# Latent output projection as three fp16 products, and a re-ordered expert stage

## The chip, the cores and the metric

The kernel runs on one core of one Trainium2 chip. The metric is the device time of one execution in microseconds (us). One change is made to it; what is asked is the time with the change against the time without.

## What is computed

A decoder of two layers on x of shape [128, 64, 128] (128 sequences of 64 tokens, 128 features), each layer an attention, a cross-attention and an expert layer, each with its residual and a layernorm. The change touches two of the six sub-layers, the attention of the second layer (with latent heads of 64) and its expert layer:

```
def _L1_attn_ref(x, Wq, bq, Wk, bk, Wv, bv, Wo, bo, Wc):
    q = (x @ Wq + bq).reshape(Bv, Tv, N_HEAD, HEAD_DIM)
    k = (x @ Wk + bk).reshape(Bv, Tv, N_HEAD, LATENT)
    v = (x @ Wv + bv).reshape(Bv, Tv, N_HEAD, LATENT)
    ...
    y = jnp.einsum('bhts,bshl->bthl', att, v).reshape(Bv, Tv, N_HEAD * LATENT)
    return y @ Wo + bo

def _L1_ffn_ref(x, Wg, ln_scale, ln_bias, W1, b1, W2, b2):
    logits = xt @ Wg.T
    top1 = jnp.argmax(logits, axis=-1)
    ...
    xhat = (xt - mu) * jax.lax.rsqrt(var + LN_EPS)
    def body(y, p):
        h = jax.nn.gelu((xhat * s_e + b_e) @ w1 + bb1, approximate=False)
        out = h @ w2 + bb2
        mask = (top1 == eid)[:, None].astype(out.dtype)
        return (y + mask * out, None)
```

Everything is float32. `y @ Wo` has an inner dimension of 16 x 64 = 1024; there are 8 experts with 32 hidden units.

## The kernel before

The six sub-layers run one after another, each in a function of its own; between them the tokens go through DRAM, and each function has a short preparation block of its own ahead of its main block. A block starts when every engine has ended the one before. Semaphores order the work inside a block, and each engine runs its instructions in the order in which the functions `group` or `step` write them. In the profile the layer's digit is left out of names: `l_attn` is the latent attention, `l_ffn` in the last 170 us is the last expert stage.

`latent_attention` takes the 8192 tokens in 64 tiles of 128, eight to a group; groups 2 to 5 (tiles 16 to 47) are a loop, the others are written out. In tile step t TensorE does: `scores(t)`, in six of eight steps a projection item of the next group (behind the scores where t is odd, at the step's end where it is even), `outputs(t-3)`, the first half of the transposes of the attention output of tile t-2 (`transpose_o(t-2, 0)`), half of the values' projection for t+1, the transposed row maxima, `values(t-1)`, `lower_scores(t)` (the maxima are taken from the scores), `transpose_o(t-2, 1)` and the other half of the values' projection. The transposes go into one PSUM bank, `o_turned`; ScalarE copies it to `oT` (L1995), and `outputs` (L2262) multiplies the eight 128-column pieces of `oT` with the eight of `wo`, float32 on both sides, adding into `y_ps`. VectorE does in step t: `row_max(t)`, `residual(t-3)`, `spread_max(t)` (L2067, L2070), `scale(t-1)` (reciprocals L2081, products L2086), and then the layernorm's statistics of tile t-4. `scores(t+1)` waits for `scale(t-1)`.

`top1_experts` takes the tokens in 16 steps of 512. Per step of 512 tokens (four tiles of 128) TensorE turns x (L2685) and, apart from it, the normalized x (L2692), makes the logits from turned x (L2700) and the hidden units of all experts from turned normalized x (L2727). VectorE finds the best expert (`route`, five small operations) and writes it as one-hot rows; TensorE turns these (L2709) and spreads them to masks over the hidden units (L2718), VectorE multiplies them in (`mask`, L2628), and `outputs` sums two products with `w2` (L2738) and one of the one-hot rows with the bias `b2` (L2739). GpSimd makes the layernorm's scale factors from the moments, those of the inputs (`inner_rstd`, L2500 and L2502) and those of the outputs, and normalizes the outputs (`layernorm`, L2507, L2511, L2517). Its order in step s is `inner_rstd(s+2)`, `layernorm(s-1)`.

A note for reading: a float32 product shows as two rows of TensorE, a 16-bit one as one.

## Time and profile before

| | |
|---|---|
| median of three runs | 1808.29 us (1806.16 to 1816.42) |
| profiled execution | 1803.87 us, its span 1802.2 us |
| mean granted TensorE clock | 0.876 |
| TensorE busy | 1351.5 us (75%) |
| VectorE busy | 1106.6 us (61%) |
| ScalarE busy | 686.9 us (38%) |
| GpSimd busy | 530.7 us (29%) |
| latent stage, first to last tile step | 763 to 1282 us |
| last expert stage, main block | 1637 to 1799 us |

The shares are means over six stages with different limits; the two stages of the change have to be read apart. In the rows below PE is TensorE (PEld its weight loads), DVE VectorE, ACT ScalarE, POOL GpSimd, SP the engine that issues DMAs. A matmul's end is modelled, so what counts is the time from the start of one to the start of the next.

### The profile page before, as it was taken

How to read it: one execution, taken by the hardware profiler on the slowest of the kernel's cores; microseconds unless marked ns; L12 is line 12 of the kernel's file. 1: busy time of each engine (PE TensorE's matmuls, PEld its weight loads, DVE VectorE, ACT ScalarE, POOL GpSimd, SP SyncE). 2: the span in 40 equal slices, each digit the busy share in tenths (PEclk: the TensorE clock that was granted, in tenths of full speed). 3: DMA queues.
4: the chain of work that ended last, by engine and by line, in shares of the span. 5: the costliest groups of instructions: out<-in, count | busy, mean ns of one | idle time of the engine just before them, and what ended most of it. 6: DMA issues, size and time to landing. Idle time of an engine off the chain costs nothing. (4 is left out here: it accounts for less than half of the span.)

```text
span 1802.2 us, 43054 instructions
## 1 busy us (share of the span) xinstructions
PE 1351.5 (75%) x16284; PEld 950.8 (53%) x16469; DVE 1106.6 (61%) x2895; ACT 686.9 (38%) x1042; POOL 530.7 (29%) x571
## 2 busy tenths in 40 slices
PE   2898468878846463599999899999466777645997
PEld 1666334545526452357766666676334545423665
DVE  5888536677756832256666566665436777754775
ACT  1333146555521020144444444444146556522331
POOL 4577600243253112000221022021200342241665
PEclk9999779999975555699999999999779999976998
DMA  1122335455534501220221221120235555422221
GB/s 47 48 79 72 84 79 125 113 147 153 110 100 126 167 12 56 59 58 21 67 61 39 48 60 43 32 60 13 57 84 117 144 143 137 113 87 65 87 88 59
DMA packets 204946, 146.78 MB, mean 81 GB/s; under 512 B 18724, under 2 KB 177667, under 8 KB 204772
## 3 DMA queue, kind: packets, MB, share of 16 engines
q1 hardware_dynamic: 162660, 122.45, 27.1%
q10 hardware_dynamic: 41600, 20.97, 4.1%
q8 instruction: 131, 2.15, 0.5%
q0 software_dynamic: 512, 0.85, 0.2%
q14 instruction: 43, 0.35, 0.1%
HBM read 70.51 MB, written 26.74 MB: 54 GB/s over the span
## 5 line engine op out<-in xcount | busy, mean ns | idle before, releaser
L538 DVE TRANSPOSE_TENSOR_REDUCE l_xattn_mt<-l_xattn_score 128x32 f32<-128x1024 f32 x128 | 159.0, 1242 | 102.1 <-PE l_xattn_score L692 100.7
L479 ACT ACTIVATE l_xattn_prob<-l_xattn_score 128x1024 f32<-128x1024 f32 x128 | 131.0, 1024 | 183.9 <-PE l_xattn_score L707 183.9
L1995 ACT ACTIVATE l_attn_oT<-l_attn_o_turned 128x512 f32<-128x512 f32 x128 | 76.1, 594 | 164.6 <-PE l_attn_o_turned L2251 164.6
L2262 PE MATMUL l_attn_extra<-l_attn_wo,l_attn_oT 128*128 128x128 f32 x1024 | 129.2, 279 | 2.5 <-ACT l_attn_oT L1995 1.9
L2262 PEld LDWEIGHTS l_attn_extra<-l_attn_wo,l_attn_oT 128*128 128x128 f32 x1024 | 120.3, 192 | 13.4 <-issue 8.1
L2058 DVE TRANSPOSE_TENSOR_REDUCE l_attn_mt<-l_attn_score 128x32 f32<-128x1024 f32 x64 | 80.0, 1250 | 73.6 <-PE l_attn_score L2196 73.6
L1940 POOL TENSOR_SCALAR l_attn_var_eps<-l_attn_mv 128x8 f32<-128x8 f32 x8 | 2.0, 250 | 404.4 <-DVE l_attn_mv L2109 404.4
L692 PE MATMUL l_xattn_score<-q_st,k_st 128*64 128x256 f16 x1024 | 86.8, 295 | 34.4 <-DMA k_st<-l_xattn_k_lo 25.1
L415 POOL TENSOR_SCALAR l_xattn_var_eps<-l_xattn_mv 128x8 f32<-128x8 f32 x16 | 9.8, 610 | 321.2 <-DVE l_xattn_mv L584 321.2
L2004 ACT ACTIVATE l_attn_prob<-l_attn_score 128x1024 f32<-128x1024 f32 x64 | 65.6, 1024 | 96.6 <-PE l_attn_score L2213 96.6
L549 DVE TENSOR_TENSOR l_xattn_lower<-l_xattn_mc,neg_own 64x1024 bf16<-64x1024 bf16 x128 | 96.8, 756 | 4.4
L707 PE MATMUL l_xattn_score<-l_xattn_lower,of_own 128*128 128x512 bf16 x193 | 67.6, 407 | 39.6 <-DVE l_xattn_lower L549 34.7
L423 POOL TENSOR_SCALAR l_xattn_y<-l_xattn_y,l_xattn_mv,l_xattn_rstd 128x128 f32<-128x128 f32 x112 | 96.1, 872 | 2.6 <-POOL l_xattn_rstd L417 2.6
L722 PE MATMUL l_xattn_av_ps<-l_xattn_prob,l_xattn_v_st 128*32 128x64 f32 x4096 | 89.4, 226 | 3.0 <-ACT l_xattn_prob L479 2.6
L692 PEld LDWEIGHTS l_xattn_score<-q_st,k_st 128*64 128x64 f16 x1024 | 48.9, 114 | 71.4 <-issue 51.6
L1988 ACT ACTIVATE l_attn_v<-l_attn_bank 128x512 f32<-128x512 f32 x128 | 76.9, 600 | 22.3 <-PE l_attn_bank L2181 19.3
L408 POOL TENSOR_TENSOR l_xattn_x_res<-l_xattn_x_res,l_xattn_bo_all 128x1024 f32<-128x1024 f32 x16 | 38.3, 2391 | 156.0 <-DMA l_xattn_x_res<-after_l_attn 155.7
L2251 PE MATMUL l_attn_o_turned<-ident,l_attn_o 128*128 128x128 f32 x512 | 76.9, 273 | 0.8 <-ACT l_attn_oT L1995 0.8
L722 PEld LDWEIGHTS l_xattn_av_ps<-l_xattn_prob,l_xattn_v_st 128*32 128x32 f32 x4096 | 69.7, 112 | 11.0 <-ACT l_xattn_prob L479 6.5
L2224 PE MATMUL l_attn_score<-l_attn_v,l_attn_prob 64*64 64x65 f32 x3584 | 74.1, 223 | 0.0
L493 ACT ACTIVATE l_xattn_av<-l_xattn_av_ps 128x256 f32<-128x256 f32 x128 | 49.2, 385 | 64.6 <-PE l_xattn_av_ps L722 62.8
L2086 DVE TENSOR_TENSOR l_attn_o<-l_attn_score,l_attn_recip 128x448 f32<-128x448 f32 x128 | 73.2, 614 | 0.0
(358 smaller groups left out, 3273.0 us busy)
## 6 DMA issues: line engine op xcount, KB each, us to landing
q_st<-l_xattn_q_hi SPq DMA_DIRECT2D x128, 64.0 KB
k_st<-l_xattn_k_hi SPq DMA_DIRECT2D x32, 256.0 KB, 5.4
l_xattn_num<-l_xattn_av SPq DMA_DIRECT2D x32, 256.0 KB, 6.1
l_xattn_x_res<-after_l_attn ACTq DMA_DIRECT2D x16, 512.0 KB, 4.0
l_xattn_rec<-l_xattn_recs SPq DMA_DIRECT2D x64, 128.0 KB
after_l_xattn<-l_xattn_y SPq DMA_DIRECT2D x16, 512.0 KB, 6.8
l_ffn_x<-after_l_xattn SPq DMA_DIRECT2D x32, 256.0 KB, 2.8
l_xattn_x<-after_l_attn ACTq DMA_DIRECT2D x12, 512.0 KB, 4.5
```

The source lines that it names most:

```text
L423: nc.gpsimd.tensor_scalar(y[:, t, :], y[:, t, :], mv[:, t, 0:1], rstd[:, t:t + 1], ALU.subtract, ALU.mult).then_inc(ln_done, 1)
L479: nc.scalar.activation(prob[:, t2, :], score[t2][:, :, :].rearrange("p a c -> p (a c)"), ACT.Exp)\
L538: nc.vector.tensor_reduce(mt[:, :], score[t2][:, :, :].rearrange("p a (c q) -> p (a c) q", q=32), AX.X, ALU.max, apply_transpose=True).the ...
L549: nc.vector.tensor_tensor(lower[0:64, t2, :, :], mc[:, :].unsqueeze(1).to_broadcast([64, 32, 32]), c.neg_own[0:64, :, :], ALU.mult).then_i ...
L692: ins = nc.tensor.matmul(s[64 * b:64 * b + 64, f // 2, 256 * (f % 2):256 * (f % 2) + 256], k_st[:, u, f, tok], q_st[:, u, f, :, tok], star ...
L722: ins = nc.tensor.matmul(av_ps[32 * qd:32 * qd + 32, j, :], v_st[:, u, r, h, :], prob[:, r % 2, S * h:S * h + S], start=True, stop=True)
L1988: nc.scalar.activation(v_sb[:, slot, 8 * k:8 * k + 8, 0:LATENT], bank[k][:, :].rearrange("p (h d) -> p h d", d=LATENT), ACT.Copy).then_inc ...
L1995: nc.scalar.activation(oT[:, :, :].rearrange("p (h c) q -> p h c q", h=2)[:, :, 2 * k:2 * k + 2, :], o_turned[:, :].rearrange("p (h c q) - ...
L2058: nc.vector.tensor_reduce(mt[:, :], score[t2][:, :, :].rearrange("p a (c q) -> p (a c) q", q=32), AX.X, ALU.max, apply_transpose=True).the ...
L2224: return nc.tensor.matmul(out[64 * half:64 * half + 64, :], prob[own, t2, 8 * half + j, :], v_sb[own, slot, 8 * half + j, :], start=True, ...
L2251: ins = nc.tensor.transpose(turned_to[:, :, m // 2, b, :], o_sb[:, t2, b, h:h + 2, :].rearrange("p h d -> p (h d)"), c.ident[:, :])
L2262: ins = nc.tensor.matmul(y_ps, oT[:, m, :], wo[:, m, :], start=(m == 0), stop=(m == WO_CHUNKS - 1))
```

## The change

In the latent stage the weight `wo` is split in the preparation into an fp16 part and the fp16 rest (`wo_s`). ScalarE's copy of the turned output is written as fp16 (`oT_hi`), a new VectorE operation `low_oT` subtracts it from PSUM and writes the rest (`oT_lo`), and `outputs` makes three fp16 products for each of the eight pieces (high x high, high x low, low x high). `transpose_o` now waits for `low_oT` before it writes the bank again.

In the expert stage x itself is not turned any more: logits are made from turned normalized x. The bias `b2` is split into three bf16 parts that are stacked in 24 rows, and the one-hot rows are written three times side by side, so that one bf16 product gives the bias; the one-hot rows are copied once, straight to bf16. VectorE's step is put in another order, the copy of the one-hot rows moves from ahead of ScalarE's gelu to behind it, and `turn_x_hat` moves ahead of `masks` on TensorE.

```diff
-        wo = sb("wo", [P, WO_CHUNKS, P])
+        wo_s = sb("wo_s", [P, 2, WO_CHUNKS, P], F16)
...
+                    nc.vector.tensor_copy(wo_s[:, 0, :, :], wo).then_inc(w_high, 1)
...
+                    nc.vector.tensor_tensor(wo_s[:, 1, :, :], wo, wo_s[:, 0, :, :], ALU.subtract).then_inc(w_high, 1)
...
+            def low_oT(t, k):
+                dve.wait_ge(ot_hi_ok, 2 * t + k + 1)
+                nc.vector.tensor_tensor(oT_lo[:, :, :].rearrange("p (h c) q -> p h c q", h=2)[:, :, 2 * k:2 * k + 2, :], o_turned[:, :].rearrange("p (h c q) -> p h c q", h=2, c=2),
+                                        oT_hi[:, :, :].rearrange("p (h c) q -> p h c q", h=2)[:, :, 2 * k:2 * k + 2, :], ALU.subtract)\
+                  .then_inc(ot_lo_ok, 1)
...
-                    pe.wait_ge(ot_sb, 2 * t + k)
+                    pe.wait_ge(ot_lo_ok, 2 * t + k)
...
-                    ins = nc.tensor.matmul(y_ps, oT[:, m, :], wo[:, m, :], start=(m == 0), stop=(m == WO_CHUNKS - 1))
+                    nc.tensor.matmul(y_ps, o_hi, wo_s[:, 0, m, :], start=(m == 0), stop=False)
+                    nc.tensor.matmul(y_ps, o_hi, wo_s[:, 1, m, :], start=False, stop=False)
+                    ins = nc.tensor.matmul(y_ps, o_lo, wo_s[:, 0, m, :], start=False, stop=(m == WO_CHUNKS - 1))
...
-        hot = sb("hot", [32, 2, HALF * P])
-        hot_b = sb("hot_b", [32, HALF * P], BF16)
+        hot = sb("hot", [32, 2, HALF * P], BF16)
...
-                sp.dma_start(b2[0:EXPERTS, :], w["b2"]).then_inc(w_loaded, DMA)
+                for k in range(3):
+                    sp.dma_start(b2_rows[EXPERTS * k:EXPERTS * k + EXPERTS, k, :], w["b2"]).then_inc(w_loaded, DMA)
...
+                nc.vector.tensor_copy(b2_part[0][:, :, :], b2_rows[:, :, :]).then_inc(b2_split, 1)
...
+                nc.vector.tensor_tensor(b2[:, :], b2_part[1][:, 0, :], b2_part[2][:, 2, :], ALU.add).then_inc(b2_split, 1)
...
             def step(s):
-                if s.after(1).live(STEPS):
-                    copy_xT(s.after(1))
                 if s.live(STEPS):
+                    gelu(s)
                     copy_hot(s)
-                    gelu(s)
...
             def logits(m):
-                pe.wait_ge(xT_sb, m.n + 1)
+                pe.wait_ge(xhT_sb, m.n + 1)
```

Three places show how the order moves. The first is VectorE in a tile step of the latent stage without a projection item, before and then with the change.

```order
L2067 TENSOR_REDUCE l_attn_mc<-l_attn_extra 64x32
L2070 TENSOR_TENSOR l_attn_lower<-l_attn_mc,neg_own 64x1024
L2081 RECIPROCAL l_attn_recip<-l_attn_extra 128x2
L2081 RECIPROCAL l_attn_recip<-l_attn_score 128x7 x2
L2086 TENSOR_TENSOR l_attn_o<-l_attn_extra,l_attn_recip 128x2x64
L2086 TENSOR_TENSOR l_attn_o<-l_attn_score,l_attn_recip 128x448 x2
L2101 BN_STATS l_attn_stats<-l_attn_y 128x6
```

```order
L2070 TENSOR_REDUCE l_attn_mc<-l_attn_extra 64x32
L2073 TENSOR_TENSOR l_attn_lower<-l_attn_mc,neg_own 64x1024
L2095 TENSOR_TENSOR l_attn_oT_lo<-l_attn_o_turned,l_attn_oT_hi 128x2x256
L2084 RECIPROCAL l_attn_recip<-l_attn_extra 128x2
L2084 RECIPROCAL l_attn_recip<-l_attn_score 128x7 x2
L2089 TENSOR_TENSOR l_attn_o<-l_attn_extra,l_attn_recip 128x2x64
L2089 TENSOR_TENSOR l_attn_o<-l_attn_score,l_attn_recip 128x448 x2
L2095 TENSOR_TENSOR l_attn_oT_lo<-l_attn_o_turned,l_attn_oT_hi 128x2x256
```

One subtraction (L2095) now stands between the lowering mask and the reciprocals, the other behind the scaling.

The second is VectorE in a full step of the expert stage: `x_hat` is the normalized input, `mv_in` the moments of the inputs, `mv` those of the outputs. Before, and then with the change:

```order
L2620 CAST l_ffn_hot_b<-l_ffn_hot 32x512
L2593 TENSOR_SCALAR l_ffn_x_hat<-l_ffn_x,l_ffn_mv_in,l_ffn_in_scale 128x128 x4
L2635 TENSOR_TENSOR l_ffn_y<-l_ffn_y_ps,l_ffn_x_res 128x512
L2628 TENSOR_TENSOR l_ffn_own<-l_ffn_hid,l_ffn_m_ps 128x512 x2
L2601 TENSOR_REDUCE l_ffn_top<-l_ffn_l_ps 128x4
L2603 TENSOR_TENSOR l_ffn_is_top<-l_ffn_l_ps,l_ffn_top 128x32
L2606 TENSOR_TENSOR l_ffn_is_top<-l_ffn_is_top,l_ffn_rank 128x32
L2609 TENSOR_REDUCE l_ffn_best<-l_ffn_is_top 128x4
L2613 TENSOR_TENSOR l_ffn_one_hot<-l_ffn_rank,l_ffn_best 128x4x8
L2576 BN_STATS l_ffn_stats_in<-l_ffn_x 128x6 x4
L2583 BN_AGGR l_ffn_mv_in<-l_ffn_stats_in 128x2 x4
L2643 BN_STATS l_ffn_stats<-l_ffn_y 128x6 x4
```

```order
L2610 BN_STATS l_ffn_stats_in<-l_ffn_x 128x6 x4
L2617 BN_AGGR l_ffn_mv_in<-l_ffn_stats_in 128x2 x4
L2666 TENSOR_TENSOR l_ffn_y<-l_ffn_y_ps,l_ffn_x_res 128x512
L2659 TENSOR_TENSOR l_ffn_own<-l_ffn_hid,l_ffn_m_ps 128x512 x2
L2635 TENSOR_REDUCE l_ffn_top<-l_ffn_l_ps 128x4
L2637 TENSOR_TENSOR l_ffn_is_top<-l_ffn_l_ps,l_ffn_top 128x32
L2640 TENSOR_TENSOR l_ffn_is_top<-l_ffn_is_top,l_ffn_rank 128x32
L2643 TENSOR_REDUCE l_ffn_best<-l_ffn_is_top 128x4
L2648 TENSOR_TENSOR l_ffn_one_hot<-l_ffn_rank,l_ffn_best 128x4x24
L2627 TENSOR_SCALAR l_ffn_x_hat<-l_ffn_x,l_ffn_mv_in,l_ffn_in_scale 128x128 x4
L2674 BN_STATS l_ffn_stats<-l_ffn_y 128x6 x4
L2681 BN_AGGR l_ffn_mv<-l_ffn_stats 128x2 x4
```

The cast is gone, the inputs' moments moved from behind the routing to the front, and the normalization from the front to between the routing and the outputs' moments; it is now that of step s+2, whose moments are made in the same step, and no longer that of s+1.

The third is TensorE in the expert stage from the last output product of a step on, before and then with the change.

```order
L2739 MATMUL l_ffn_y_ps<-l_ffn_b,l_ffn_hot 128x128
L2718 MATMUL l_ffn_m_ps<-l_ffn_hot_b,l_ffn_spread 128x512 x2
L2692 MATMUL l_ffn_turned<-ident,l_ffn_x_hat 128x128 x4
L2700 MATMUL l_ffn_l_ps<-l_ffn_gate_cols,l_ffn_xT 128x8 x4
L2685 MATMUL l_ffn_turned<-ident,l_ffn_x 128x128 x4
L2727 MATMUL l_ffn_h_ps<-l_ffn_xhT,l_ffn_w_s 128x512 x2
```

```order
L2761 MATMUL l_ffn_y_ps<-l_ffn_b,l_ffn_hot 128x128
L2714 MATMUL l_ffn_turned<-ident,l_ffn_x_hat 128x128 x4
L2740 MATMUL l_ffn_m_ps<-l_ffn_hot,l_ffn_spread 128x512 x2
L2722 MATMUL l_ffn_l_ps<-l_ffn_gate_cols,l_ffn_xhT 128x8 x4
L2749 MATMUL l_ffn_h_ps<-l_ffn_xhT,l_ffn_w_s 128x512 x2
```

The transposes of x are gone, those of normalized x stand ahead of the masks, and only the masks stand between them and the logits that read their copy.

## Rows read from the trace of the kernel before

**Rows 1.** Table of windows, middle of both stages: busy us per engine, granted clock, DMA.
```profile
820.00:1240.00 420.00, 397.69 (x5866) 288.68 (x5917) 259.29 (x667) 189.55 (x299) 64.30 (x72) 1.00 0.21 46
1660.00:1762.00 102.00, 102.00 (x575) 70.53 (x575) 74.48 (x325) 32.72 (x56) 64.56 (x88) 0.97 0.28 83
```
**Rows 2.** Time line of a latent tile step outside the loop: start, length, engine, line.
```profile
1241.89 2.05 PE L2262 MATMUL l_attn_extra<-l_attn_wo,l_attn_oT 128*128 128x128 f32 x16
1243.78 0.60 PE L2251 MATMUL l_attn_o_turned<-ident,l_attn_o 128*128 128x128 f32 x4
1244.22 0.38 PE L2179 MATMUL l_attn_bank<-l_attn_wv_s,l_attn_xT_hi 128*128 128x512 f16 x1
1244.43 0.38 PE L2180 MATMUL l_attn_bank<-l_attn_wv_s,l_attn_xT_hi 128*128 128x512 f16 x1
...
1245.56 0.68 DVE L2070 TENSOR_TENSOR l_attn_lower<-l_attn_mc,neg_own 64x1024 bf16<-64x1024 bf16 x1
...
1246.64 0.17 DVE L2081 RECIPROCAL l_attn_recip<-l_attn_extra 128x2 f32<-128x2 f32 x1 [0.39 <-PE l_attn_extra L2224]
...
1248.42 0.60 PE L2191 MATMUL l_attn_score<-causal,ident_b 128*128 128x512 bf16 x2 [0.20 <-DVE l_attn_o L2086]
```
**Rows 3.** Time line, tile steps in the loop.
```profile
1042.57 0.59 PE L2191 MATMUL l_attn_score<-causal,ident_b 128*128 128x512 bf16 x2
...
1047.88 0.68 DVE L2070 TENSOR_TENSOR l_attn_lower<-l_attn_mc,neg_own 64x1024 bf16<-64x1024 bf16 x1
...
1049.14 0.17 DVE L2081 RECIPROCAL l_attn_recip<-l_attn_extra 128x2 f32<-128x2 f32 x1 [0.58 <-PE l_attn_extra L2224]
```
**Rows 4.** Groups by line, 820 to 1240 us: busy us, mean ns, idle before.
```profile
L2262 PEld LDWEIGHTS l_attn_extra<-l_attn_wo,l_attn_oT 128*128 128x128 f32 x832 | 97.8, 192 | 8.5 <-issue 6.7
...
L2179 PEld LDWEIGHTS l_attn_bank<-l_attn_wv_s,l_attn_xT_hi 128*128 128x128 f16 x105 | 10.3, 98 | 0.0
...
L2044 DVE TENSOR_TENSOR l_attn_xT_lo<-l_attn_bank,l_attn_xT_hi 128x512 f16<-128x512 f32 x12 | 8.0, 666 | 0.0
```
**Rows 5.** Time line of TensorE in an expert step.
```profile
1699.92 0.71 PE L2738 MATMUL l_ffn_y_ps<-l_ffn_w,l_ffn_own 128*128 128x128 f32 x4
1700.57 0.48 PE L2739 MATMUL l_ffn_y_ps<-l_ffn_b,l_ffn_hot 32*128 32x128 f32 x2
1700.98 0.71 PE L2738 MATMUL l_ffn_y_ps<-l_ffn_w,l_ffn_own 128*128 128x128 f32 x4
```
**Rows 6.** Time line of GpSimd and VectorE, expert stage; last, L2511 by line.
```profile
1638.90 0.24 POOL L2500 TENSOR_SCALAR l_ffn_in_var<-l_ffn_mv_in 128x4 f32<-128x4 f32 x1 [6.73 <-DVE l_ffn_mv_in L2583]
...
1640.41 1.12 DVE L2593 TENSOR_SCALAR l_ffn_x_hat<-l_ffn_x,l_ffn_mv_in,l_ffn_in_scale 128x128 f32<-128x128 f32 x4 [1.72 <-POOL l_ffn_in_scale L2502]
...
1708.90 0.84 DVE L2643 BATCH_NORM_STATS2 l_ffn_stats<-l_ffn_y 128x6 f32<-128x128 f32 x4
1710.09 0.38 DVE L2650 BATCH_NORM_AGGREGATE l_ffn_mv<-l_ffn_stats 128x2 f32<-128x6 f32 x4 [0.35 <-DVE l_ffn_stats L2643]
...
1781.91 0.23 POOL L2507 TENSOR_SCALAR l_ffn_var_eps<-l_ffn_mv 128x4 f32<-128x4 f32 x1 [2.90 <-DVE l_ffn_mv L2650]
...
1783.48 3.13 POOL L2517 TENSOR_SCALAR l_ffn_y<-l_ffn_y,l_ffn_mv,l_ffn_rstd 128x128 f32<-128x128 f32 x4 [0.21 <-POOL l_ffn_rstd L2511]
...
L2511 POOL TENSOR_TENSOR l_ffn_rstd<-l_ffn_var_eps,l_ffn_neg_half x16: 1037/1129/1440, 1667.2 to 1796.5; 128x4 f32<-128x4 f32 x16
```
**Rows 7.** Time line: preparation of the latent stage, first work of the expert stage.
```profile
736.85 0.68 DVE L1845 CAST l_attn_wv_s<-l_attn_o 128x1024 f16<-128x1024 f32 x1
...
1637.30 1.09 PE L2685 MATMUL l_ffn_turned<-ident,l_ffn_x 128*128 128x128 f32 x4 [0.55 <-PEq L2394]
```
**Rows 8.** Time line: VectorE's first and 13th moments, the stage's last work.
```profile
1666.25 0.38 DVE L2650 BATCH_NORM_AGGREGATE l_ffn_mv<-l_ffn_stats 128x2 f32<-128x6 f32 x4
...
1773.72 0.38 DVE L2650 BATCH_NORM_AGGREGATE l_ffn_mv<-l_ffn_stats 128x2 f32<-128x6 f32 x4 [0.27 <-DVE l_ffn_stats L2643]
...
1797.56 1.12 DVE L2675 TENSOR_SCALAR l_ffn_y<-l_ffn_y,l_ffn_mv,l_ffn_rstd 128x128 f32<-128x128 f32 x4 [1.59 <-POOL l_ffn_rstd L2511]
```

## What was predicted

> **What bounds the kernel now.** I read the table of windows first, because the change touches two stages that do not overlap: the latent attention stage (its 64 tile steps run from 763 to 1282 us) and the last stage, the experts (1637 to 1799 us). It shows TensorE busy for 397.7 of 420 us in the middle of the first and for all of 102 us in the second, at a granted clock of 1.00 and 0.97 [rows 1]. So TensorE sets the pace now, and the question in each stage is what is late next once TensorE has less to do. For that I read the time lines.
>
> In a latent tile step, the output projection takes 1241.89 to 1243.78, that is 1.89 us for eight float32 products, each seen as two rows [rows 2]. VectorE scales the attention output of the tile before, and the next scores wait for it: 0.20 us of TensorE's idle time at 1248.42 [rows 2]. VectorE has a gap just ahead of that scaling: the lowering mask ends at 1245.56 + 0.68 = 1246.24, the reciprocal starts at 1246.64 [rows 2]. In the looped part of the stage (tiles 16 to 47) the gap is wider, 1048.56 to 1049.14 [rows 3]. Where a step ends in a projection item, TensorE does not wait: scores follow the item at 1042.57 [rows 3].
>
> In an expert step, the projection of one 128-token tile is four rows of w2 (1699.92 to 1700.57, 0.65 us) and two rows of the bias (to 1700.98, 0.41 us), four times a step [rows 5].
>
> **Latent stage, what TensorE gains.** Eight float32 products become 24 in fp16. The trace has no run of 128-column fp16 products that change weights each time. Lower bound: a 512-column fp16 product takes 1244.43 - 1244.22 = 0.215 us, so 128 columns take 0.054. Upper bound: an fp16 load of 128 columns has a row of 98 ns [rows 4], and if none of it is hidden a product costs 0.098. Nearest is the float32 chain itself: its loads have rows of 192 ns [rows 4] and yet its products follow each other every 1.89/16 = 0.118, so 0.61 of a load's row; 0.61 x 98 = 0.060 at most, and the moving side says 0.054. I take 0.056, plus 0.10 for the first: 24 x 0.056 + 0.10 = 1.44 us. Gain 0.45 a tile, 64 x 0.45 = 28.8 us.
>
> **Latent stage, what VectorE gives back.** Two subtractions low_oT, PSUM to fp16, 512 columns: the like of xT_lo, 0.67 us each [rows 4]. The one for k=0 stands between the lowering mask and the scaling. Outside the loop it would end at 1246.24 + 0.05 + 0.67 = 1246.96, less the 0.05 by which such rows overlap, so the scaling starts 0.28 late and the scores wait that much longer. In the loop it ends at 1049.28 against 1049.14, 0.14 late. After an item at the step's end (12 tiles in the loop, 9 outside) TensorE has some 0.14 of slack: 0 in the loop, 0.14 outside. Sum: 20 x 0.14 + 9 x 0.14 + 23 x 0.28 = 10.5 us. The second subtraction, behind the scaling, is hidden by the next scores (1.1 us on TensorE); queued behind it are the statistics and the row maximum, which has to wait for those scores anyway. TensorE's second group of transposes now waits for the first subtraction, about 0.1 us later than today, but in front of a wait it has anyway. ScalarE's two copies only change type. At the end of the stage nothing overlaps: the last four hand-overs get a subtraction each, 4 x 0.67, and one of them stands behind a scaling, in all 3.3 us. In the preparation VectorE's last work gets a cast (0.68 us for the same 1024 columns, [rows 7]) and a subtraction (twice a 0.67 one, less overlap: 1.2): 1.9 us, all exposed, because the next block starts when VectorE is done. Latent stage: -28.8 + 10.5 + 3.3 + 1.9 = -13.1 us.
>
> **Expert stage, TensorE.** A step starts every 8.66 us. Four transposes of x go (0.44 us as in rows 2 from 1243.78 to 1244.22, with the change of source about 0.6), and the bias becomes one 16-bit product of 0.054 plus the same change of array shape, so about 0.14 instead of 0.41: 4 x 0.27 = 1.1 us. That leaves 7.0. Logits now wait for ScalarE's copy of the turned, normalized x, with only the mask products between: some 0.4 us of waiting. TensorE alone would allow 7.4 us a step.
>
> **Expert stage, the new ring.** VectorE's order is turned round: the statistics of the inputs two steps on come first, their normalization after routing, and the moments of the output last. GpSimd's order is unchanged: scale factors of the inputs, then the output's layernorm. This closes a ring that was open before: moments(s-1) release layernorm(s-1) on GpSimd; behind it stand the scale factors for s+3; VectorE waits for them before it normalizes; and moments(s) stand behind that. Before, the normalization used factors finished a step earlier. One turn from rows: 0.19 us to wake GpSimd; its layernorm from 1781.91 to 1783.48 + 3.13 = 1786.61, 4.70; the scale factors from 1638.90 until VectorE starts at 1640.41, 1.51; the normalization 1.11, less 0.08 of overlap; statistics and moments from 1708.90 to 1710.09 + 0.38 = 1710.47, 1.57 [rows 6]. Sum 9.00 us. The power on GpSimd took 1.04 us in that layernorm, but its median is 1.13 and its longest 1.44 [rows 6]; I add 0.2 and take 9.2, bounds 9.0 and 9.6. That is longer than 7.4 and longer than today's 8.66: the ring binds, and TensorE's gain of 1.3 us a step is not cashed.
>
> The ring turns 12 times, from moments(0) to moments(12), because no inputs are left to normalize after step 13. Today those 12 steps end at 1666.25 + 0.38 = 1666.63 and 1773.72 + 0.38 = 1774.10, 107.5 us apart [rows 8], with two of them stretched by a gated clock (the 0.97 of rows 1); then 12 x 9.2 = 110.4: +2.9. From the stage's start to moments(0) it is 29.3 us today; one TensorE pass fewer at its head, but the same chain of normalizing, turning and hidden products: 28.5, -0.8. From moments(12) to the end of the stage today 1797.56 + 1.12 - 1774.10 = 24.6 [rows 8]; then residual, mask and routing 3.1, one-hot turn 0.5, outputs(14) 3.15, masks 0.5, residual and mask 1.7, outputs(15) 3.15 at full clock (5.7 at half), residual and moments 2.4, GpSimd 2.3, last normalization 1.1: 17.9 to 20.4, so 19.2, -5.4. In the preparation two more small loads and seven VectorE operations that split the bias stand on the way to the block's end: TensorE starts at 1637.30 today, 0.3 us after VectorE has ended [rows 7]; two issues of 0.3 and about 2.4 us of short dependent operations: +3.1. Expert stage: 2.9 - 0.8 - 5.4 + 3.1 = -0.2 us.
>
> **Sum.** -13.1 - 0.2 = -13.3 us. The profiled execution took 1803.87 us (its span is 1802.2), so 1790.6. It lies 4.4 us under the median of the runs shown, 1808.29, from which the sum gives 1795.0. I forecast 1793 us.
>
> **Rivals.** A: the fp16 products cost more than 0.056. Place: the 24 products of L2262's successor, on the path of every tile. With loads fully exposed (0.098) a projection takes 2.45 us, 1.01 over my value: +65 us, 1858. The change breaks even where a projection takes 1.44 + 13.3/64 = 1.65 us, at 0.065 us a product. For it: no row shows such a chain. Against it: 192 ns loads are already hidden to 0.118. The Trainium skill, page TensorE: Matmul & The Clock Gate, section Back-to-back issue gap, speaks for this rival: a stream of load and matmul pairs runs at about 81 ns per product of 128 columns. By that a projection takes 24 x 0.081 + 0.10 = 2.04 us, 0.6 over my value, and the kernel 1793 + 38 = 1831 us. No run here shows it so far. Chance 0.10.
>
> B: VectorE becomes the bound of the latent stage. In an odd tile it has 1.3 us more on top of about 6.2, and item subtractions, residual and masks stand in one queue; a delay of 0.3 us a tile beyond mine takes the whole latent gain: 1803 to 1812 us. For it: VectorE's share rises from 259 of 420 us [rows 1] by 52 x 1.34 = 70 to 78%. Against: its queue waits today ahead of the row maximum. Chance 0.20.
>
> C: the ring does not bind, GpSimd hides its work, and TensorE's 7.4 us set the step: 12 x 1.8 = 21.6 us less, 1771. Chance 0.07; the queues' order speaks against it.
>
> D: TensorE, idle for a fifth of each expert step, loses its full clock more often. At half clock its step is near 14 us. Today the two gated steps in the ring's stretch cost 107.5 - 12 x 8.66 = 3.6 us together; a few such stretches, longer since the engine idles, add 5 to 15 us: 1798 to 1808. Chance 0.08.
>
> **Chances.** Forecast 0.55, its own range 1784 to 1801. The range over all: C and A stay out (0.17), so it runs from 1780 to 1814. A measurement of this kernel can tell about 0.5%, 9 us, from no change: faster than 1799 is my forecast but for its upper end, and C: 0.60; within 0.5% B, D and that end: 0.28; slower A and a little of B: 0.12.
>
> **What would show it.** Right: the fp16 projection takes near 1.44 us a tile, steps outside the loop near 7.45 and scores' waits grow to about 0.5 us; in the expert stage the step is 9.2 us, VectorE's idle time ahead of the normalization is put down to GpSimd's scale factors and is about 2 us a step, and TensorE has gaps. Wrong: fp16 products every 0.08 us; a row maximum that starts later than 1.2 us after the scores; expert steps at or under 8 us; a granted clock well under 1 in the middle of the expert stage.

## The result, and the profile after

| | before | with the change |
|---|---|---|
| median | 1811.22 us (1806.16 to 1816.42, four runs) | 1788.98 us (1777.29 to 1794.66, four runs) |
| ratio | | 0.9885, 95% interval 0.9850 to 0.9919 |
| same kernel once more, beside the experiments | 1808.90 us | 1785.42 us, ratio 0.9856 (0.9833 to 0.9879) |
| profiled execution | 1803.87 us, span 1802.2 | 1794.66 us, span 1792.9 |

The kernel became faster by 1.2 to 1.4%. The two profiled executions differ by only 9 us, but stages that the change does not touch took 10.7 us longer in the second: the latent stage starts at 716.97 us instead of 711.78, and the cross-attention behind it took 347.95 us instead of 342.4 (343.5 in the repeated run of the changed kernel). So I compare the two stages by themselves, each from the first VectorE row of its preparation to its last row:

| stage | before | after | difference | predicted |
|---|---|---|---|---|
| latent: preparation up to the first scores | 51.4 | 53.0 | +1.6 | +1.9 |
| latent: 63 steps, scores to scores | 500.5 | 477.7 | -22.8 | -18.3 |
| latent: last scores to the end | 25.1 | 27.5 | +2.4 | +3.3 |
| expert: start to the first moments | 35.5 | 35.4 | -0.1 | +2.3 |
| expert: 12 turns of the ring | 107.5 | 111.0 | +3.5 | +2.9 |
| expert: rest | 24.6 | 19.95 | -4.6 | -5.4 |
| sum | | | -20.0 | -13.3 |

The table of windows, as in [rows 1], with the change:

```profile
820.00:1240.00 420.00, 404.24 (x6623) 271.49 (x6622) 339.14 (x813) 198.38 (x312) 73.38 (x82) 1.00 0.21 47
1660.00:1762.00 102.00, 96.75 (x480) 59.00 (x479) 69.78 (x313) 27.46 (x45) 62.78 (x89) 0.88 0.28 83
```

VectorE went from 259 to 339 us of the 420 in the latent window, 81%. In the expert window TensorE has idle time and its granted clock is down from 0.97 to 0.88. The time line of a latent step outside the loop answers to [rows 2] (first TensorE, then VectorE; of the 24 products the first three of this step and the first of the next stand here):

```profile
1219.95 0.23 PE L2282 MATMUL l_attn_extra<-l_attn_wo_s,l_attn_oT_hi 128*128 128x128 f16 x1
1220.01 0.22 PE L2283 MATMUL l_attn_extra<-l_attn_wo_s,l_attn_oT_hi 128*128 128x128 f16 x1
1220.07 0.22 PE L2284 MATMUL l_attn_extra<-l_attn_wo_s,l_attn_oT_lo 128*128 128x128 f16 x1
...
1221.30 0.61 PE L2269 MATMUL l_attn_o_turned<-ident,l_attn_o 128*128 128x128 f32 x4
...
1226.07 0.60 PE L2209 MATMUL l_attn_score<-causal,ident_b 128*128 128x512 bf16 x2 [0.27 <-DVE l_attn_o L2089]
...
1227.16 0.23 PE L2282 MATMUL l_attn_extra<-l_attn_wo_s,l_attn_oT_hi 128*128 128x128 f16 x1
```

```profile
1222.84 0.22 DVE L2070 TENSOR_REDUCE l_attn_mc<-l_attn_extra 64x32 bf16<-64x64 f32 x1 [1.05 <-PE l_attn_extra L2224]
1223.09 0.68 DVE L2073 TENSOR_TENSOR l_attn_lower<-l_attn_mc,neg_own 64x1024 bf16<-64x1024 bf16 x1
1223.70 0.68 DVE L2095 TENSOR_TENSOR l_attn_oT_lo<-l_attn_o_turned,l_attn_oT_hi 128x512 f16<-128x512 f32 x1
1224.30 0.15 DVE L2084 RECIPROCAL l_attn_recip<-l_attn_extra 128x2 f32<-128x2 f32 x1
...
1226.25 0.69 DVE L2095 TENSOR_TENSOR l_attn_oT_lo<-l_attn_o_turned,l_attn_oT_hi 128x512 f16<-128x512 f32 x1 [0.24 <-ACT l_attn_oT_hi L1998]
```

The projection takes 1219.95 to 1221.30, 1.35 us instead of 1.89: 24 products of 0.056 us and nothing for the first. From the mask's start to the reciprocals it is 1.21 us, against 1.08 before ([rows 2]). In the loop it was 1.26 before ([rows 3]) and is 1.26 now (1073.34 to 1074.60). So the first subtraction costs the scaling 0.13 us outside the loop and nothing inside. Steps without an item fell from 7.62 to 7.21 us outside the loop and from 7.82 to 7.29 in it.

In the expert stage the ring is to be seen on GpSimd and VectorE, one turn from moments to moments (answers to [rows 6]):

```profile
1676.58 0.38 DVE L2681 BATCH_NORM_AGGREGATE l_ffn_mv<-l_ffn_stats 128x2 f32<-128x6 f32 x4 [0.34 <-DVE l_ffn_stats L2674]
...
1683.56 1.12 DVE L2627 TENSOR_SCALAR l_ffn_x_hat<-l_ffn_x,l_ffn_mv_in,l_ffn_in_scale 128x128 f32<-128x128 f32 x4 [1.67 <-POOL l_ffn_in_scale L2543]
1684.59 0.86 DVE L2674 BATCH_NORM_STATS2 l_ffn_stats<-l_ffn_y 128x6 f32<-128x128 f32 x4
1685.81 0.38 DVE L2681 BATCH_NORM_AGGREGATE l_ffn_mv<-l_ffn_stats 128x2 f32<-128x6 f32 x4 [0.36 <-DVE l_ffn_stats L2674]
```

```profile
1677.17 0.23 POOL L2548 TENSOR_SCALAR l_ffn_var_eps<-l_ffn_mv 128x4 f32<-128x4 f32 x1 [3.08 <-DVE l_ffn_mv L2681]
1677.56 1.04 POOL L2552 TENSOR_TENSOR l_ffn_rstd<-l_ffn_var_eps,l_ffn_neg_half 128x4 f32<-128x4 f32 x1 [0.17 <-POOL l_ffn_var_eps L2548]
1678.81 3.15 POOL L2558 TENSOR_SCALAR l_ffn_y<-l_ffn_y,l_ffn_mv,l_ffn_rstd 128x128 f32<-128x128 f32 x4 [0.22 <-POOL l_ffn_rstd L2552]
1681.93 0.23 POOL L2541 TENSOR_SCALAR l_ffn_in_var<-l_ffn_mv_in 128x4 f32<-128x4 f32 x1
1682.25 1.04 POOL L2543 TENSOR_TENSOR l_ffn_in_scale<-l_ffn_in_var,l_ffn_neg_half 128x4 f32<-128x4 f32 x1
```

Moments end at 1676.96; GpSimd starts 0.21 later, needs 4.76 us to its next item (1677.17 to 1681.93), 1.63 more pass until VectorE normalizes, then 1.03 and 1.60: 9.23 us, ending at 1686.19. All twelve turns lie between 9.14 and 9.31. Each engine waits for the other in turn, GpSimd 3.1 us and VectorE 1.7, and neither is near full: GpSimd is busy for 62.78 and VectorE for 69.78 of the 102 us. The waits over 1660 to 1770 us (total, times, longest):

```profile
POOL l_ffn_var_eps L2548 <- DVE l_ffn_mv L2681: 37.1, 12, 3.1
...
DVE l_ffn_x_hat L2627 <- POOL l_ffn_in_scale L2543: 20.5, 12, 2.3
```

TensorE looks like the bound here, 96.75 of 102 us busy, and is not. Part of that is time stretched by the clock. Two steps of its time line:

```profile
1679.79 3.60 PE L2749 MATMUL l_ffn_h_ps<-l_ffn_xhT,l_ffn_w_s 128*128 128x512 f32 x4
...
1689.18 1.96 PE L2749 MATMUL l_ffn_h_ps<-l_ffn_xhT,l_ffn_w_s 128*128 128x512 f32 x4
```

The same hidden products take 1.96 us at full clock and 3.60 at half. Up to 1715 us a step of 7.75 us mostly alternates with one of 9.44 that has a stretch of half clock in it. That is some 8.6 us on the average, less than the ring's 9.25. So TensorE catches up with VectorE's work, waits (1.95 us for the one-hot rows at 1718.98), and loses the difference in two steps of 11.00 and 10.84 us around 1724.

### The profile page after: what moved, and what is told of

The parts are those of the page before. It is cut to its first block and busy times, and to the rows that moved or that the text cites. A ratio compares the mean times of both kernels' runs of the same rounds, so it can differ in the third digit from the quotient of the medians.

```text
span 1792.9 us, 44128 instructions
## 1 busy us (share of the span) xinstructions
PE 1359.2 (76%) x16853; PEld 901.3 (50%) x16853; DVE 1183.1 (66%) x3016; ACT 679.0 (38%) x1026; POOL 528.2 (29%) x571
## 5 line engine op out<-in xcount | busy, mean ns | idle before, releaser
L1998 ACT ACTIVATE l_attn_oT_hi<-l_attn_o_turned 128x512 f16<-128x512 f32 x128 | 76.1, 594 | 140.9 <-PE l_attn_o_turned L2269 140.9
L707 PE MATMUL l_xattn_score<-l_xattn_lower,of_own 128*128 128x512 bf16 x256 | 85.1, 417 | 24.1 <-DVE l_xattn_lower L549 23.1
L2095 DVE TENSOR_TENSOR l_attn_oT_lo<-l_attn_o_turned,l_attn_oT_hi 128x512 f16<-128x512 f32 x128 | 87.5, 684 | 14.7 <-ACT l_attn_oT_hi L1998 14.7
L2282 PE MATMUL l_attn_extra<-l_attn_wo_s,l_attn_oT_hi 128*128 128x128 f16 x512 | 91.6, 223 | 5.3 <-DVE l_attn_oT_lo L2095 5.3
L2283 PE MATMUL l_attn_extra<-l_attn_wo_s,l_attn_oT_hi 128*128 128x128 f16 x512 | 91.2, 222 | 0.0
L2284 PE MATMUL l_attn_extra<-l_attn_wo_s,l_attn_oT_lo 128*128 128x128 f16 x512 | 91.2, 222 | 0.0
```

Of the source, the lines that this page charges most:

```text
L707: ins = nc.tensor.matmul(score[t2][:, half, :], c.of_own[:, :], lower[:, t2, 16 * half:16 * half + 16, :].rearrange("p a q -> p (a q)"), s ...
L2095: nc.vector.tensor_tensor(oT_lo[:, :, :].rearrange("p (h c) q -> p h c q", h=2)[:, :, 2 * k:2 * k + 2, :], o_turned[:, :].rearrange("p (h ...
L2282: nc.tensor.matmul(y_ps, o_hi, wo_s[:, 0, m, :], start=(m == 0), stop=False)
L2283: nc.tensor.matmul(y_ps, o_hi, wo_s[:, 1, m, :], start=False, stop=False)
L2284: ins = nc.tensor.matmul(y_ps, o_lo, wo_s[:, 0, m, :], start=False, stop=(m == WO_CHUNKS - 1))
```

## The experiments

My theory: the latent gain comes from the shorter projection, which lies on a chain through TensorE and VectorE in every tile; the expert part is worth nothing because the ring gives back what TensorE saves. Rivals: VectorE's queue bounds the latent stage; TensorE with its clock bounds the expert stage. First each part alone, and two edits of the ring. Ratios are to the kernel before, run beside each group of four experiments (medians 1809.48, 1808.71 and 1808.90 us). Where a difference of times is said to be from the changed kernel, it is from its first median, 1788.98; from its second (e12) it is 3.6 us more.

**e1, the latent part alone.**

> The kernel before with the latent part of the change alone (fp16 projection, split Wo, low_oT). Theory (the two parts are independent, as the two traces' stage times say): the latent stage falls from 576.9 to about 558 us, the expert stage stays at 167.5 us, in all -18.7 us against the kernel before. Rival (the expert part carries a share of the gain that the stage times hide, because unchanged stages moved by 5 us either way between the two profiled executions): this kernel gains 10 us or less.

Measured: 1787.35 us, ratio 0.9886 (0.9858 to 0.9913). Latent stage 556.5 us, 20.4 less than before; expert stage 168.1. Nearly the whole gain is the latent part's.

**e2, the expert part alone.**

> The kernel before with the expert part of the change alone. Theory (the ring between VectorE and GpSimd gives back what TensorE saves): expert stage 166 us against 167.5, moments(0) to moments(12) 12 x 9.25 = 111 us against 107.5, so -1 us in all, no difference that can be told. Rival (TensorE's saving of 1.3 us a step is cashed): -12 us or more.

Measured: 1805.84 us, ratio 0.9976 (0.9958 to 0.9995), 3.6 us by the medians. The 12 turns took 111.5 us. In this profiled execution the stage took 170.8 us, since the full clock came late at its head. The product of the two ratios, 0.9862, lies between the two that the whole change gave: the parts add up, and the expert part is worth 0.05 to 0.4%.

**e3, the ring opened.**

```diff
-                if s.after(2).live(STEPS):
-                    normalise_inputs(s.after(2))
                 if s.after(-1).live(STEPS):
                     moments(s.after(-1))
+                if s.after(2).live(STEPS):
+                    normalise_inputs(s.after(2))
```

> The changed kernel with the last two items of VectorE's expert step swapped: the output's moments ahead of the inputs' normalization. Ring theory: the loop moments, layernorm, scale factors, normalization, moments now spans two steps (4.7 + 1.5 + 1.1 + the next step's statistics, residual, masks, routing and moments of about 6.1 = 13.4 us, 6.7 a step), so TensorE sets the step at about 7.7 us: moments(0) to moments(12) fall from 111.0 to about 93 us, the kernel by 18 us against the changed one. Rival 1 (TensorE is the bound, its rows fill 96 of 100 us of that stretch and its clock is what costs): turns stay at 9 us or more and the time within 4 us of the changed kernel. Rival 2 (the gate falls on gaps that the ring makes): clock returns to 0.97 or more in that stretch and steps to 7.4 us, -22 us.

Measured: 1774.91 us, ratio 0.9792 (0.9766 to 0.9818). The 12 turns take 96.3 us instead of 111.0, ten of them 7.55 to 8.04 us; the other two, 9.37 and 9.58, have TensorE at half clock in them. I had expected 93 us, and 18 us off the changed kernel's time; it is 14.1. VectorE's rows:

```profile
1700.01 0.38 DVE L2681 BATCH_NORM_AGGREGATE l_ffn_mv<-l_ffn_stats 128x2 f32<-128x6 f32 x4 [0.35 <-DVE l_ffn_stats L2674]
1700.36 1.12 DVE L2627 TENSOR_SCALAR l_ffn_x_hat<-l_ffn_x,l_ffn_mv_in,l_ffn_in_scale 128x128 f32<-128x128 f32 x4
...
1704.31 1.28 DVE L2659 TENSOR_TENSOR l_ffn_own<-l_ffn_hid,l_ffn_m_ps 128x512 f32<-128x512 f32 x2 [0.43 <-PE l_ffn_m_ps L2740]
...
1707.80 0.38 DVE L2681 BATCH_NORM_AGGREGATE l_ffn_mv<-l_ffn_stats 128x2 f32<-128x6 f32 x4 [0.36 <-DVE l_ffn_stats L2674]
```

The wait ahead of the normalization is gone; VectorE now waits for TensorE. Rival 1 falls. Of rival 2 the clock's part is true, 0.97 in 1660 to 1760 us; the step of 7.4 us was not reached, it is 7.7.

**e4, one more power of 4 columns on GpSimd per step, ahead of the scale factors.**

> The changed kernel with one more power of 4 columns on GpSimd ahead of the scale factors of each step (its result goes to a spare tile). Ring theory: each turn grows by one such row, 1.06 us, from 9.25 to 10.3 us, and the kernel by 12 to 15 us. Rival (TensorE or its clock sets the step): GpSimd is busy 12.8 of 20 us and takes it in its idle time, turn and time unchanged within 3 us.

Measured: 1800.29 us, ratio 0.9957 (0.9938 to 0.9976), 11.3 us over the changed kernel. Turns of 10.12 to 10.29, together 122.9 us, 11.9 more. The additional row and the wait:

```profile
1697.22 1.04 POOL L2544 TENSOR_TENSOR l_ffn_in_spare<-l_ffn_in_var,l_ffn_neg_half 128x4 f32<-128x4 f32 x1
1698.23 1.01 POOL L2545 TENSOR_TENSOR l_ffn_in_scale<-l_ffn_in_var,l_ffn_neg_half 128x4 f32<-128x4 f32 x1
```

```profile
1699.51 1.11 DVE L2629 TENSOR_SCALAR l_ffn_x_hat<-l_ffn_x,l_ffn_mv_in,l_ffn_in_scale 128x128 f32<-128x128 f32 x4 [2.73 <-POOL l_ffn_in_scale L2545]
```

GpSimd is busy for 62% of that stretch in the changed kernel, and yet passes on every microsecond. With e3 this shows the ring: made longer it costs its length, opened it no longer sets the turn.

**e9, e3 with the additional power of e4.**

> The kernel of e3 (moments first) with the additional power on GpSimd of e4. Ring theory: over two steps the loop is 13.4 + 1.06 = 14.5 us, 7.2 a step, still under TensorE's 7.7, so the time is that of e3 (1774.9 us) within 3 us. Rival (GpSimd's work itself, not the closed ring, costs): +11 us as in e4, 1786.

Measured: 1781.12 us, ratio 0.9826 (0.9801 to 0.9851), 6.2 over e3, more than expected. The 12 turns took 99.7 us, 3.4 more than in e3, where e4 added 11.9; four long turns (9.31 to 9.69) instead of two have the half clock in them, at 1.7 us each, which is those 3.4. What made the half clock come twice more is open; e11 below, open as well and without the additional power, has three such turns (9.25 to 9.74). The remaining difference lies outside the expert stage: the latent stage, the same code, took 563.8 us against 558.5. The trace bears the ring out; the medians alone would leave the rival open.

**e5, two products instead of three.**

```diff
-                    nc.tensor.matmul(y_ps, o_hi, wo_s[:, 1, m, :], start=False, stop=False)
```

> The changed kernel without the product of the high part of the latent output with the low part of Wo: 16 fp16 products a tile instead of 24 (this leaves out a part of the result). Theory (a tile step is one chain through TensorE and VectorE, and the projection lies on it in every tile): 8 x 0.056 = 0.45 us less a tile, in items' tiles as well, 64 x 0.45 = 29 us less than the changed kernel. Rival (rival B of the prediction, VectorE's queue sets the latent stage's step): the wait for the row maxima shrinks from the side of TensorE only, under half of it arrives, 0 to -12 us.

Measured: 1764.79 us, ratio 0.9761 (0.9718 to 0.9803), 24 us under the changed kernel's first median, 21 under its second. Steps without an item fell from 7.21 to 6.77 and from 7.29 to 6.84: the full 0.45. But the profiled latent stage fell only by 14.9: in six steps with r = 5 (r is the tile's place in its group of eight, counted from 0; here with an item) it rose from 8.12 to 8.8 or 8.9. VectorE, and GpSimd at the same time:

```profile
1164.84 2.09 DVE L2073 TENSOR_TENSOR l_attn_lower<-l_attn_mc,neg_own 64x1024 bf16<-64x1024 bf16 x1
```

```profile
1163.89 2.50 POOL L1937 TENSOR_TENSOR l_attn_x_res<-l_attn_x_res,l_attn_bo_all 128x512 f32<-128x512 f32 x2
```

The mask takes 2.09 us instead of 0.68 and ends 0.54 after GpSimd's additions; more on it in the last section. Steps with r = 1, whose item stands behind the scores, fell only by 0.14 to 0.16 us, those with r = 3 by 0.16 to 0.35. VectorE has more to do there: one such step (from 1083.68 us in the changed kernel) has it busy for 6.87 of 7.77 us, the step ahead of it 5.73 of 7.29. So in these tiles, 13 of 64, the rival is right in part. The step in which the loop starts anew rose from 9.88 to 11.13 us. Behind the stage's first three steps, nearly all others show the full 0.44 or 0.45.

**e7, the first subtraction twice.**

> The changed kernel with the first subtraction, low_oT(t - 2, 0), done twice (the first time into a spare tile). Theory of one chain: 0.6 us more between mask and scaling, less 0.14 us of slack in the loop: 32 x 0.46 + 31 x 0.6 = 33 us more, steps of about 7.8 us. Rival (VectorE has slack, TensorE alone sets the step; its share was 81%): under 10 us more.

Measured: 1820.28 us, ratio 1.0065 (1.0041 to 1.0089); the 63 steps took 509.75 us, 32.0 more. Steps without an item take 7.81, 0.60 more outside the loop and 0.52 in it. So 0.45 us from TensorE and 0.60 us of VectorE both count, outside the loop in full, in one and the same step: neither engine is the bound, the chain through both is.

**e8, the second subtraction twice.**

> The changed kernel with the second subtraction, low_oT(t - 2, 1), done twice. By the prediction that one is hidden by the next scores: the row maximum starts up to 0.6 us later, but TensorE has 1.35 us of projection, transposes and values ahead of the transposes of the maxima, and VectorE waits there 1.05 us. So 0 in even tiles, and in the 21 tiles with items, where VectorE has two subtractions and a residual between row maximum and mask, up to 0.6 us: 0 to +13 us, likeliest +8. Rival (VectorE is the bound everywhere): +38 us.

Measured: 1812.49 us, ratio 1.0017 (0.9994 to 1.0041), 23.5 over the changed kernel; my expectation of 8, at most 13, missed. Plain steps outside the loop took about 7.64. TensorE shows why:

```profile
1233.76 0.63 PE L2217 MATMUL l_attn_score<-q_st,k_st 128*64 128x256 f16 x8
1234.75 0.23 PE L2285 MATMUL l_attn_extra<-l_attn_wo_s,l_attn_oT_hi 128*128 128x128 f16 x1 [0.36 <-DVE l_attn_oT_lo L2098]
```

I had looked at the row maximum, which is queued behind the subtraction, and not at the projection, which waits for the subtraction itself. In the changed kernel the subtraction ends at 1226.94 and the projection starts at 1227.16: the cover is 0.22 us, so 0.6 more leaves some 0.4 bare.

**e10, e8 with the products that read the high part first.**

```diff
-                pe.wait_ge(ot_lo_ok, 2 * t + 2)
+                pe.wait_ge(ot_hi_ok, 2 * t + 2)
...
+                pe.wait_ge(ot_lo_ok, 2 * t + 2)
+                for m in range(WO_CHUNKS):
+                    o_lo = oT_lo[:, m, :]
```

> The kernel of e8 (second subtraction twice) with the projection's order changed: the 16 products that read the high part first, and only then the wait for the low part and the 8 products that read it. In e8 the projection waited for low_oT(k=1), which ended 0.3 us after the scores (waits of 11.8 + 8.1 us at the first product in the stretch 820 to 1240). Theory: with 0.9 us of products ahead of that wait it is covered again; plain steps return from 7.64 to 7.2 us, item tiles stay; the time falls from 1812 to about 1797 us. Rival (VectorE's later row maximum is what costs in e8): steps stay at 7.6 us, 1812.

Measured: 1794.88 us, ratio 0.9908 (0.9883 to 0.9933); plain steps are back at 7.21. The 16 products ahead of the wait cover the subtraction, which confirms the reading of e8. Steps with r = 5 take 8.90 us instead of 8.12; the last section has their masks.

**e6, the first subtraction ahead of the mask.**

> The changed kernel with low_oT(t - 2, 0) moved ahead of the lowering mask, into VectorE's wait for the transposed row maxima (1.05 us of idle time there outside the loop). ScalarE's copy ends at 1222.54, the maxima come at 1222.82. Theory (each microsecond of VectorE between the maxima and the scaling counts): the subtraction ends 0.4 us after the maxima come, so mask +0.4 and scaling -0.2 us outside the loop: between -0.2 and +0.1 us a tile, in all -10 to +5 us, likeliest -5. Rival (only TensorE counts): no difference.

Measured: 1798.41 us, ratio 0.9944 (0.9922 to 0.9966), 9.4 slower than the changed kernel: outside what I expected. Waits over 820 to 1240 us:

```profile
DVE l_attn_oT_lo L2095 <- ACT l_attn_oT_hi L1998: 42.1, 93, 0.8
...
DVE l_attn_recip L2084 <- PE l_attn_extra L2242: 23.1, 54, 1.5
```

The spread of the maxima (`mc`) moved with the mask, and in the code `values` waits for it ahead of its last heads. So the values came some 0.2 us later, and the reciprocals, which I had counted 0.2 us earlier, waited for them. The wait for `oT_hi` only stands in place of the changed kernel's wait for the maxima (45.6 us in the same stretch). Plain steps: 7.32 and 7.51 us.

**e11, a faster kernel:** e3 with the high products first, with b2's rows loaded from ScalarE's queue, and with the split of b2 moved behind the first statistics of the loop.

> The kernel of e3 with three more edits: the high products of the latent projection first (as in e10), b2's three rows loaded from ScalarE's queue, and the split of b2 moved out of the preparation into VectorE's waits at the head of the expert loop. Expected: latent stage 558.5 us as in e3 or up to 2 us less (the waits for low_oT in item tiles, 2.2 us in the changed kernel); preparation of the expert stage from 9.1 to about 5.9 us; stage 154.8 to about 152 us; the kernel 3 to 5 us under e3, near 1771. Rival (the head of the stage waits for VectorE anyway): no difference from e3.

Measured: 1770.38 us, ratio 0.9782 (0.9760 to 0.9804), on a chip on which the changed kernel had 0.9856. From e3, 0.9792 (0.9766 to 0.9818), the ratio can't tell it; what the three further edits gave is read from the stages. Preparation of the expert stage 6.2 us instead of 8.9, stage 152.7; latent stage 554.2, of which 3.6 us are gained at the end of the stage, where nothing covers the last subtraction. There the last projection starts in the changed kernel, and then in e11, so:

```profile
1266.63 0.28 PE L2282 MATMUL l_attn_extra<-l_attn_wo_s,l_attn_oT_hi 128*128 128x128 f16 x1 [1.42 <-DVE l_attn_oT_lo L2095]
```

```profile
1261.64 0.23 PE L2281 MATMUL l_attn_extra<-l_attn_wo_s,l_attn_oT_hi 128*128 128x128 f16 x1 [0.69 <-ACT l_attn_oT_hi L1998]
```

**e12, the changed kernel once more.**

> The changed kernel itself once more, beside the others on one chip. Expected: ratio 0.9885 to the kernel before as measured (0.985 to 0.992), latent stage 558 us, 12 turns of 9.25 us in the expert stage, whatever the unchanged stages do from one execution to the next.

Measured: 1785.42 us, ratio 0.9856 (0.9833 to 0.9879); latent stage 558.2 us, turns of 9.14 to 9.31.

## Why the prediction was right, and where it was off

**The time.** Forecast 1793 us, measured 1789 and 1785. The sum was -13.3 us, the two stages gave -20.0. That the first profiled execution, 1794.66 us, is so near the forecast is chance: the unchanged stages took 10.7 us more in it. Luck is also in the 1793 itself: from the median of all four runs of the kernel before, 1811.22, the sum gives 1797.9, 9 us too much. The forecast was set between 1795.0, from the median then known, and 1790.6, from the lower profiled execution, and that hid part of what the sum missed.

**The opening reading** took TensorE, busy for 397.7 of 420 us, as what sets the pace of the latent stage. It was too simple: a step of the changed kernel is a chain through TensorE and VectorE (e5, e7), and before the change, too, the scores waited 0.20 us for VectorE's scaling ([rows 2]).

**The latent gain, mis-sized.** The term was 24 x 0.056 + 0.10 = 1.44 us, gain 0.45. The pace of 0.056 was right, to the third digit; the 0.10 for the first product is not there. Gain 0.54 a tile, 64 x 0.09 = 5.8 us more than predicted: this term is most of the miss. Loads of 99 ns, fully hidden, stand behind the pace:

```profile
L2282 PEld LDWEIGHTS l_attn_extra<-l_attn_wo_s,l_attn_oT_hi 128*128 128x128 f16 x416 | 41.0, 99 | 8.9 <-issue 5.3 <-DVE l_attn_oT_lo L2095 2.2
```

Rival A is out. The Trainium skill, page TensorE: Matmul & The Clock Gate, section Back-to-back issue gap, states about 81 ns per product of 128 columns in a stream of loads and matmuls, from which 1831 us had followed. The traces do not agree for these pairs, and the measurement decides: 0.056 us a product in 62 of the changed kernel's 64 tiles, 0.105 in the two at half clock. The same section's formula for isolated products, 128/2.4 + 2.5 = 56 ns, is what this stream shows at full clock.

**VectorE's delay of the scaling.** Predicted 0.28 us outside the loop and 0.14 inside, measured 0.13 and 0: the rows overlap at both hand-overs, and I had counted an overlap at one and a gap at the other. The mechanism is shown by e7. That the sum of 10.5 us was nearly what was lost is luck: 63 x 0.54 = 34.0 gained less 22.8 seen is 11.2, but it went to other places. Item tiles, whose steps fell by 0.05 to 0.5 us, took some 6.5 of it (1.6 of that in six longer masks, see the last section), steps without an item 2.1, and the first tile behind the loop's turn, 7.82 to 8.86 us, 1.6. So the predicted signs in the profile, a step near 7.45 and scores waiting 0.5 us, were wrong: 7.21 and 0.27. That the second subtraction is hidden was right, with a cover of only 0.22 us that I had not worked out (e8).

**Rival B**, VectorE as the bound, had a true core: a time that VectorE adds counts, outside the loop in full (e7). It did not decide, because what the change adds there mostly fell into gaps. In tiles with an item behind the scores VectorE is close to being the bound (e5).

**The expert stage.** The ring was forecast at 9.2 us a turn and took 9.25; the parts were 0.21, 4.76, 1.63, 1.03 and 1.60 against 0.19, 4.70, 1.51, 1.03 and 1.57. The 0.2 that I had added for a slower power was wrong in its reason, the power took 1.04 us; the scale factors took 0.12 more. Preparation +3.1 was right: 5.85 to 8.92 us. The head was underrated: with its preparation it came out at -0.1 instead of +2.3, but that stretch is 35.4 and 36.1 us in two executions of the same kernel. That the ring is the cause is shown by e3, e4 and e9. Rival C, 1771 us, is what the change would have given with the ring open: e3 had 1774.9.

**Rival D**, the clock: it did fall, 0.88 in the window of 102 us, and it cost the changed kernel next to nothing, since the ring ran at 9.25 us through full and half clock alike. In e6, e7, e8 and e10, whose expert stage is the same code, one turn of twelve took 9.95 to 10.01 us. It stands behind 13.7 us at half clock; the longest such stretch in the changed kernel's ring is 10.2 us. A lower clock costs once the ring is open: two of e3's twelve turns took about 9.5 us instead of 7.7.

## What to carry to other kernels

When an order of instructions is turned round, write down the loop of who releases whom through all queues, add up its rows and divide by the number of steps that it spans: that number, not any engine's busy share, was the step time here, and swapping two items made the loop span two steps and gave 10 to 14 us. A step in which two engines hand over to each other has no single bound: what each adds on the chain counts in full, and what is hidden is hidden by a cover that should be worked out in numbers. When a product of several parts is accumulated, put the parts whose operands are ready first ahead of the wait.

## What the runs showed of the hardware that I had not expected

**VectorE's mask waits for GpSimd's additions.** The lowering mask, two bf16 inputs from SBUF, normally takes 0.68 us. In the changed kernel six of 64 took 0.95, in e5 six took 2.00 to 2.09, in e10 six took 1.53 to 1.62; each of these overlaps a row of GpSimd's L1937 (an addition of two SBUF inputs, 1.27 us each), and ends 0.54 to 0.56 us after one of them. In e8 six took 0.80 to 0.91. In e7 none overlaps and none takes over 0.74. The Trainium skill, page SBUF — State Buffer, section Who interferes with whom, states that a VectorE instruction with two SBUF inputs contends with a GpSimd instruction that reads SBUF, and that the later one waits for the whole instruction; where the mask met one addition, the traces agree. In two things they do not, and there the measurement decides. In e5 the mask (from 1164.84) also waited through the second addition, which began only at 1165.12; in e12 that went the other way:

```profile
934.09 2.94 POOL L1937 TENSOR_TENSOR l_attn_x_res<-l_attn_x_res,l_attn_bo_all 128x512 f32<-128x512 f32 x2 [1.28 <-DMA l_attn_x_res<-after_l_ffn]
934.86 1.04 DVE L2073 TENSOR_TENSOR l_attn_lower<-l_attn_mc,neg_own 64x1024 bf16<-64x1024 bf16 x1
```

The mask waited for the first addition alone, and the second took 1.71 us instead of 1.27; what decides which of the two goes first is open. And, the second thing, seven masks of the changed kernel that started during a GpSimd row with one SBUF tensor as input (L1951) took 0.68 us as usual. No run was made for this alone, so it rests on the coincidence in these traces. It would explain why shortening TensorE's part by 0.45 us made a tile 0.7 to 0.8 us longer: the mask moved into the additions.

**The clock went down with TensorE's idle time.** Over 1660 to 1760 us, busy time of TensorE and granted clock, of e1, e3 and e4:

```profile
1660.00:1760.00 100.00, 100.00 (x569) 69.05 (x567) 74.03 (x329) 32.45 (x56) 67.59 (x93) 0.98 0.29 84
```

```profile
1660.00:1760.00 100.00, 96.49 (x522) 60.14 (x522) 74.47 (x324) 29.46 (x49) 69.31 (x98) 0.97 0.30 90
```

```profile
1660.00:1760.00 100.00, 89.18 (x408) 53.99 (x406) 61.33 (x275) 24.45 (x40) 66.05 (x90) 0.83 0.26 77
```

In e1 TensorE is busy throughout; in e3 it needs nearly all of 7.7 us, in e4 it gets a turn of 10.2 us for the same work. The clock was 0.98 in e1. With the changed kernel's work for TensorE it was 0.97, 0.95 and 0.94 with the ring open (e3, e9, e11), 0.88 with turns of 9.25 us (the changed kernel) and 0.83 with turns of 10.2 (e4). The stretched rows fill part of the idle time, so the busy share falls less than the work.

**Unchanged code** gave 342.4 to 347.95 us for the same cross-attention stage, and the latent stage of e3 and e9, the same code, 558.5 and 563.8. A few microseconds of a profiled execution are not to be explained from one trace; stage times and step times that repeat are.
